# First attention's logits over all 128 rows of the array, with zero-padded queries

## What was changed

For every unit GpSimd makes a second pair of query copies, Qz: one holds the queries with the rows of the second sub-head multiplied by zero, the other those with the rows of the first multiplied by zero. The logits' products take all 128 rows of K as weights and one of the two copies as the moving operand. So each step has four products over the whole array, where it had two pairs of products on half of it. A semaphore (qw) holds the first logits of a unit until its copies are made. Qz has two buffers, and a unit's copies wait until the logits of the unit two before are done. Two more columns of constants hold the masks.

```diff
@@ -475,7 +475,7 @@
     nident = sb("nident", (128, 128), BF16)
     Qn2 = sb("Qn", (128, 4, 128), BF16)
     Qn = [flat(Qn2[:, 2 * i:2 * i + 2, :]) for i in range(2)]
-    lneps, lntiny, mhalf, shiftb, mone = (cst[:, i:i + 1] for i in range(5))
+    lneps, lntiny, mhalf, shiftb, mone, upper, lower = (cst[:, i:i + 1] for i in range(7))
 
     s1 = contextlib.ExitStack()
     W3 = [sb(f"w3_{n}", (128, NCH, D), BF16, s1) for n in "qkv"]
@@ -506,6 +506,7 @@
     zz = sb("zz", (128, 2, 128), F32, s2a)
     yt = [sb(f"yt{i}", (128, 2, 128), BF16, s2a) for i in range(3)]
     cu = [sb(f"cu{i}", (128, 12), F32, s2a) for i in range(2)]
+    Qz = [sb(f"Qz{i}", (128, 2, QA), BF16, s2a) for i in range(2)]
     s2a.close()
     qb = [sb(f"qb{i}", (128, QT), BF16, s2) for i in range(QB_RING)]
     qp = [sb(f"qp{i}", (128, QT), BF16, s2) for i in range(QB_RING)]
@@ -625,8 +626,8 @@
     v_own, p_own = sem("v_own"), sem("p_own")
     qz, qz_r = sem("qz"), sem("qz_r")
     nid_v, z_po, wo_v, rows_v = (sem(n) for n in ("nid_v", "z_po", "wo_v", "rows_v"))
-    qn, s_d, s_g, s_l, s_s, s_a, s_p, s_e, s_y = (
-        sem(n) for n in ("qn", "s_d", "s_g", "s_l", "s_s", "s_a", "s_p", "s_e", "s_y"))
+    qn, qw, s_d, s_g, s_l, s_s, s_a, s_p, s_e, s_y = (
+        sem(n) for n in ("qn", "qw", "s_d", "s_g", "s_l", "s_s", "s_a", "s_p", "s_e", "s_y"))
     yev, zz_po, rms_v, yt_po = (sem(n) for n in ("yev", "zz_po", "rms_v", "yt_po"))
     bg_mm, bg_ev = sem("bg_mm"), sem("bg_ev")
     g3, qb_a, p_ev, ro_w, ro_po = (sem(n) for n in ("g3", "qb_a", "p_ev", "ro_w", "ro_po"))
@@ -773,19 +774,20 @@
                           stop=True).then_inc(bg_mm, 1)
 
         def step_l(s):
-            h, qsl = qa_unit(s // NKS)
+            h, _ = qa_unit(s // NKS)
             if s >= 2:
                 pe.wait_ge(s_s, s - 1)
                 if on_pe(s):
                     pe.wait_ge(s_p, (s - 2) // 2 + 1)
+            if s % NKS == 0:
+                pe.wait_ge(qw, s // NKS + 1)
             for jj in range(2):
                 j = 2 * (s % NKS) + jj
-                js, cs = slice(128 * j, 128 * (j + 1)), slice(QA * jj, QA * (jj + 1))
-                pe.matmul(pL[2 * (s % 2)][:, cs], K[0:64, h, js], Q[0:64, h, qsl], start=True,
-                          stop=True, tile_position=(0, 0))
-                m = pe.matmul(pL[2 * (s % 2) + 1][:, cs], K[64:128, h, js], Q[64:128, h, qsl],
+                keys, cs = K[:, h, 128 * j:128 * (j + 1)], slice(QA * jj, QA * (jj + 1))
+                pe.matmul(pL[2 * (s % 2)][:, cs], keys, Qz[s // NKS % 2][:, 0, :], start=True, stop=True)
+                m = pe.matmul(pL[2 * (s % 2) + 1][:, cs], keys, Qz[s // NKS % 2][:, 1, :],
                               start=jj == 0 or not on_pe(s), stop=not on_pe(s),
-                              tile_position=(64, 0), skip_group_check=on_pe(s))
+                              skip_group_check=on_pe(s))
             m.then_inc(s_l, 1)
 
         def step_a(s):
@@ -973,6 +975,9 @@
             own[0] += 1
 
         ve.memset(bass.AP(Vb.tensor, Vb.offset + 128, [list(Vb.ap[0]), [HB * VB, 16], [VA, HA]]), 1.0)
+        for rows, val in ((slice(0, 64), 1.0), (slice(64, 128), 0.0)):
+            ve.memset(cst[rows, 5:6], val)
+            ve.memset(cst[rows, 6:7], 1.0 - val)
         ve.memset(lneps, LN_EPS)
         ve.memset(lntiny, 1e-30)
         ve.memset(mhalf, -0.5)
@@ -1442,6 +1447,13 @@
             po.tensor_tensor(Qn[u % 2], Q[:, h, qsl], col_bc(gs[:, h:h + 1], QA),
                              OP.mult).then_inc(qn, 1)
 
+        def make_qw(u):
+            h, qsl = qa_unit(u)
+            if u >= 2:
+                po.wait_ge(s_l, NKS * (u - 1))
+            po.tensor_tensor(Qz[u % 2][:, 0, :], Q[:, h, qsl], col_bc(upper, QA), OP.mult)
+            po.tensor_tensor(Qz[u % 2][:, 1, :], Q[:, h, qsl], col_bc(lower, QA), OP.mult).then_inc(qw, 1)
+
         def y_scale(u):
             y, c = Yt[u % 2], cu[u % 2]
             r1, r2 = (every(y[:, i, :], 128, VA, 2) for i in range(2))
@@ -1495,6 +1507,8 @@
         make_qn(0)
         make_qn(1)
         po.wait_ge(evac, n_grp1)
+        make_qw(0)
+        make_qw(1)
         for ap, val in ((lora[0][0:96, :], 1.0), (lora[0][96:128, :], 0.0), (lora[1][0:96, :], 1.0),
                         (lora[1][96:128, :], 0.0), (sel[0:96, :], 0.0), (sel[96:128, :], 1.0)):
             done(po.memset(ap, val))
@@ -1520,6 +1534,7 @@
                                  in_=w_cols(di["WvB"], 512 * hf, 512)).then_inc(d_w[4 + hf], 16)
             if s >= 0 and k == 5 and s // NKS + 2 < NUA:
                 make_qn(s // NKS + 2)
+                make_qw(s // NKS + 2)
 
         def add(g):
 
```

## The computation

```
q = (x @ Wq.T).reshape(b, n, H, 2, DH).transpose(0, 2, 3, 1, 4)     # H = 8, DH = 64, n = 2048
k = (x @ Wk.T).reshape(b, n, H, 2, DH).transpose(0, 2, 3, 1, 4)
q1, q2 = (q[:, :, 0], q[:, :, 1]);  k1, k2 = (k[:, :, 0], k[:, :, 1])
L1 = jnp.einsum('bhnd,bhmd->bhnm', _l2norm(q1), _l2norm(k1)) * cos_scale
L2 = jnp.einsum('bhnd,bhmd->bhnm', _l2norm(q2), _l2norm(k2)) * cos_scale
G = jnp.tanh(delta_gain * (L1 - L2))
A1 = softmax(L1 + G);  A2 = softmax(L2 - G)
attn = A1 - lambda_full * A2
y = attn @ v      # then an RMS norm over the head's 128 channels, and the output projection
```

## The kernel as it stood

| What | us |
| --- | --- |
| Measured, median of 3 | 1625.76 |
| The profiled execution's own time | 1630.33 |
| Span in its trace (slowest core) | 1628.8 |
| TensorE busy (share of the span) | 1504.6 (92%) |
| ScalarE busy | 1224.5 (75%) |
| VectorE busy | 1077.9 (66%) |
| GpSimd busy | 516.1 (32%) |
| Logits' products, lines 784 and 786, 1024 each, pairs overlapping: sums | 198.2 and 200.4 |
| Difference products, line 805, 1024 | 196.2 |
| Value products, line 818, 4096 | 308.6 |

### One profiled run, no edit

One profiled execution on the slowest core, in us unless ns is written; L12 is line 12 of the kernel. 1 busy time (PEld: TensorE's weight loads), 2 busy tenths in 40 slices (PEclk: granted clock), 3 DMA queues, 4 the chain that ended last, 5 costly groups with the idle time before them and its releaser, 6 DMA issues.

```text
span 1628.8 us, 44437 instructions; the slowest of 8 cores (1613.9 to 1628.8 us)
## 1 busy us (share of the span) xinstructions
PE 1504.6 (92%) x13312; PEld 759.9 (47%) x13312; DVE 1077.9 (66%) x1971; ACT 1224.5 (75%) x1872; POOL 516.1 (32%) x993
## 2 busy tenths in 40 slices
PE   2899988889999999999999999999999999999998
PEld 1344434545555555555554555543334343444443
DVE  3474558878878778788887887865654645434355
ACT  1775739989999999999998999941246777878840
POOL 3110003434544444444444444453510312000001
PEclk9999989999999999999999999999999999999999
DMA  9714104320111201111111211166131243221324
GB/s 183 134 53 104 53 7 102 88 58 13 46 40 33 57 15 46 39 33 40 34 33 52 46 45 39 33 102 87 40 69 28 52 74 88 63 86 40 109 72 142
DMA packets 135063, 100.87 MB, mean 62 GB/s; under 512 B 101923, under 2 KB 120483, under 8 KB 134838
## 3 DMA queue, kind: packets, MB, share of 16 engines
q1 hardware_dynamic: 118518, 83.16, 19.9%
q0 software_dynamic: 16320, 14.88, 6.8%
HBM read 67.79 MB, written 17.83 MB: 53 GB/s over the span
## 4 chain that ended last, share of the span: by engine, by line
PE 74%; ACT 8%; issue 7%; DVE 5%; DMA 4%; POOL 1%; SPq 1%; ACTq 0%; DVEq 0%; POOLq 0%
PE pY L818 12%; PE pL L784 9%; PE pqk L687 8%; PE pD L805 6%; PE pYb L943 5%; PE pS L919 5%; PE pL L793 4%; PE pS L879 4%; PE pB L738 3%; PE pB L766 3%; PE pBc L879 3%; PE pBb L879 3%; ACT E L1368 2%; ACT xn L1403 2%; ACT Gt L1360 2%
## 5 line engine op out<-in xcount | busy, mean ns | idle before, releaser
L1192 DVE TENSOR_TENSOR Sx<-pL,Gt 128x512 f32<-128x512 f32 x512 | 351.6, 687 | 143.2 <-PE pL L786 105.9
L1403 ACT ACTIVATE xn<-pS 128x1024 bf16<-128x1024 f32 (+1 forms) x320 | 276.8, 897 | 80.3 <-PE pS L921 69.5
L1360 ACT ACTIVATE Gt<-pD 128x512 bf16<-128x512 f32 x512 | 307.0, 600 | 33.3 <-PE pD L805 25.2
L818 PE MATMUL pY<-V,E 128*128 128x129 bf16 x4096 | 308.6, 221 | 10.7 <-DVE Yt L1202 1.5
L818 PEld LDWEIGHTS pY<-V,E 128*128 128x128 bf16 x4096 | 259.2, 98 | 96.2 <-issue 48.0
L1373 ACT ACTIVATE E<-Sx 128x1024 bf16<-128x1024 f32 x256 | 272.0, 1062 | 14.2 <-DVE Sx L1194 13.7
L784 PE MATMUL pL<-Q,K 64*128 64x256 bf16 x1024 | 198.2, 273 | 21.1 <-ACT E L1368 10.4
L805 PE MATMUL pD<-Qn,K 128*128 128x256 bf16 x1024 | 196.2, 273 | 16.3 <-ACT Gt L1360 13.9
L786 PE MATMUL pL<-Q,K 64*128 64x256 bf16 x1024 | 200.4, 276 | 0.0
L1194 DVE TENSOR_TENSOR Sx<-pL,Gt 128x512 f32<-128x512 f32 x256 | 173.7, 679 | 0.0
L1370 ACT ACTIVATE E<-Sx 128x512 bf16<-128x512 f32 x256 | 162.6, 635 | 0.7 <-DVE Sx L1192 0.7
(11 more groups left out here) (226 smaller groups left out, 2377.7 us busy)
## 6 DMA issues: line engine op xcount, KB each, us to landing
x<-xN SPq DMA_DIRECT2D x32, 512.0 KB, 5.7
x<-x SPq DMA_DIRECT2D x32, 512.0 KB, 3.3
out<-x SPq DMA_DIRECT2D x16, 512.0 KB, 2.9
x<-fker SPq DMA_DIRECT2D x3, 2048.0 KB
x<-WoT SPq DMA_DIRECT2D x2, 2048.0 KB
qp<-qb SPq DMA_DIRECT2D x128, 32.0 KB, 1.8
w_q<-WqT POOLq DMA_DIRECT2D x2, 1024.0 KB, 25.3
w_k<-WkT POOLq DMA_DIRECT2D x2, 1024.0 KB, 41.8
```

What stands on the lines that cost most here:

```text
L818: m = pe.matmul(pY[sg][:, VA * b:VA * (b + 1)], E[s % E_RING][:, sg, jj, 128 * b:128 * (b + 1)], V[:, 2 * k + jj, VA * h:VA * (h + 1)], st ...
L1192: m = ve.tensor_tensor(sx[:, 0, :], pL[2 * (s % 2)][:, :], gt[:, :], OP.add)
L1360: ac.activation(Gt[r % G_RING][:, :], pD[:, :], AF.Tanh).then_inc(s_g, 1)
L1403: ac.activation(EB[s % EB_RING][:, :, q0:QT], pS[s % 2][:, :, q0:QT], AF.Exp, scale=0.125, bias=EXPB_SHIFT).then_inc(b_e, 1)
```

## On the chip

The edit cost 1.1% of the run time.

The changed kernel takes 1642.66 us, the median of three runs (1640.17 to 1646.65), against 1625.58 us before, the median of four (the three runs above and one more): 1.0106 times as long, 95% interval 1.008 to 1.0132. That is 17 us, with an interval of 13 to 21 us. Two further executions, of 1689.76 and 1832.48 us, are left out, because the cores of one die show a granted clock of 0.82 to 0.95 in them where the others show 0.99. In the profiled execution, which took 1642.66 us, the slowest core spans 1641.1 us, and the mean of the eight cores' spans went from 1620.7 to 1635.0 us.

The account below looks back on a forecast made before the run. The prediction took TensorE alone to bound the first attention. It added 3 to 8 us for lost concurrency less switches, up to 5 us for hidden switches and about 1.3 us for copies, expecting 1631 us, between 1619 and 1644.

Parts of the forecast that it names:

- Lost concurrency against saved switches: First attention, TensorE: four full products minus saved switches add 0.005 to 0.015 us a step, 3 to 8 us.
- the held logits: Where TensorE waits for ScalarE to free the logits' bank, the switch was hidden; four products cost up to 5 us more.
- GpSimd's copies: GpSimd makes two a unit, 0.614 us per product, off the path except the first unit's, about 1.3 us once.
- The way to faster: TensorE weights load fully behind neighbours and tighter order shortens engine waits: some 0.02 us a step, about 1615 us, chance 0.20.

## Looking back

### Why the prediction was right, and which term was too small

The prediction was 1631 us, between 1619 and 1644, with slower as the likeliest side (0.53). The kernel is 1.06% slower (0.8 to 1.3%), at 1642.66 us against 1625.58 us. So the side and the mechanism were right, but the 17 us are over three times the 5 us of the forecast's middle, and the time lies near the upper end of the range.

**The main cause.** Two products of 64 rows ran at the same time on the two halves of the array; four full products must run one behind another. That costs 104.3 us over the first attention: in each of 510 steps of 256 keys the four products that make the logits span 329 ns from the first start to the last, where they spanned 125 ns. What was to pay for it, the switches into and out of half-array products that are no longer needed, gave back 84.0 us: 55.7 us on the way out, from the logits to the product behind them, and 28.3 us on the way in, from the difference product before them. The distances between the starts of all other products gave back 6.6 us more, and 13.7 us remain in the mean of the cores: the stage, from its first to its last difference product, went from 829.7 to 843.4 us. Changing only the products, without the query copies, made it 842.8 us long; making only the copies left the kernel at 0.9999 of its time.

**Lost concurrency against saved switches: right, a little small.** The prediction read a switch as about 0.1 us on either side of the pairs and the full products as 0.107 to 0.11 us each, and so 5 to 15 ns more a step, 3 to 8 us. The switch measured 95 ns in and 93 ns out, the full products 109 to 110 ns, and steps whose logits are hardly ever held take 16 to 17 ns more (steps 4 and 6 of each eight, in the median from the last difference product to the product behind the logits: 530 to 546 and 527 to 544 ns). Over the stage, 104.3 us less 510 times 188 ns are 8.4 us. The forecast of 5 to 15 ns was the difference of two sums read to 0.01 us each, so some of its closeness is luck.

The Trainium skill, on the page "TensorEngine Tiling (Array Packing)", section "Key Properties", says that changing the tiling mode drains the engine. The trace agrees that a change of mode, here between the whole array and its two halves, costs time: 95 and 93 ns. That the engine drains for it no run here shows.

**The step that was too small: the held logits.** The prediction saw that where TensorE waits for ScalarE the switch was hidden in the wait, and priced this at up to 5 us, because the list of waits shows 42 of them in 370 steps, 7.9 us in all (at its own 0.1 us, 42 in 370 is 5.8 us in 512 steps). By the distances between starts, the logits begin more than 25 ns later than in the median in 179 of 510 steps before, and in 201 after; 0.1 us in 179 steps is already 18 us. The list counts idle time only, and a product counts as busy for some 0.27 us although the next may follow after 0.11 us, so a hold has to be longer than that overlap before it shows. In one held step before, the logits start 0.38 us behind the last difference product (697.87 against 697.49 us); unheld they start 0.205 us behind it, switch included, and only 0.11 us counts as idle. When held logits start does not depend on their products: in odd steps they wait for the exp on ScalarE of the step two before, and start 144 ns after its end in both kernels. In such a step the missing switch saves nothing and the four products cost in full: from the logits' start to the product behind them, 0.32 us became 0.44 us. This left 39 ns a step, 20 us in all, of the way in unpaid (28.3 us instead of 510 times 95 ns, 48 us). The prediction took TensorE alone for the limit, busy for 190.69 us of a 200 us stretch; the same line of the profile has ScalarE busy for 189.49 us, nearly as much.

The traces show that this hold is what kept the gain back. On the way in the even steps, which do not wait for that exp, gave back 84 ns each and the odd ones 27 ns; in every eighth step, held in nearly every case, the way in takes 380 ns in the median with the switch and without it. Leaving out half of the sums and exps behind the logits only shortened the hold, and the changed kernel's stage stayed 16.2 us longer than that of the old one with the same cut. When the odd steps were also made without the wait for that exp, the distance fell to 2.2 us, and the odd steps gave back 90 ns each on the way in, the even ones 84 as before. In that pair TensorE was busy for less of the time in the old kernel (465 of 500 us) than in the changed one (480), and distances elsewhere took up another 9.5 us, so the 2.2 us are not TensorE's price alone; in the distances around the logits themselves the changed kernel was 11.7 us behind, against 28.5 us with the shortened hold.

**GpSimd's copies: right.** They were put off the path but for about 1.3 us once. With the copies alone the kernel took 0.9999 of its time (0.999 to 1.0009), and the stage of the changed kernel begins 0.4 us later. The copies end some 7 steps before their logits, not 9, which changes nothing, and for the first unit 1.2 to 1.4 us before. In the changed kernel the first logits of a unit, which stand behind the wait for the copies, come 28 ns later than with the full products on uncopied queries, 1.8 us in 64 units, for a reason that is not shown; the stage is 0.6 us longer for all of it.

**The way to faster: it did not come.** It needed weights loading fully behind their neighbours and shorter waits between the engines. The first held, since full products follow one another at 109 ns. Distances elsewhere shortened by 6.6 us, and the way out gave 109 ns a step where a switch is 93, some 8 us; together that is less than the 20 us that the way in left unpaid. These 15 us, which the sum had not taken off, are why the time stayed inside the range although the held logits cost four times what it allowed. As an estimate, without them the kernel would have taken some 1658 us, outside it: that part is luck.

The prediction put the first attention at 55% of the span; it is 51% (830.1 of 1628.8 us), and no term rests on it. What stays open is how the rest of the 17 us between the measured times splits: the stage accounts for 13.7 us of it in the mean of the cores, in one profiled execution, and the interval of the 17 us begins at 13.

### What to carry to other kernels

Half-array pairs are worth what their concurrency saves less one switch on each side; here four products of 256 columns lose 204 ns a step when they are made one behind another, and two switches are 188 ns. A switch that fell inside a wait cost nothing here, and taking it away gave nothing back (380 ns on the way in with it and without it): before counting a saving in every step, count the steps in which the instruction is held there. Read such holds from the distances between starts, not from idle time, where products are pipelined and recorded longer than the distance between them.

### What the hardware showed that was not expected

The two products of a pair on the two halves begin 3 to 6 ns apart in five of six pairs, and 16 to 18 ns in the others. 64-row pairs of 256 columns follow each other at 108 to 120 ns, little more than the 109 to 110 ns of single full products. Rows of zeros in the moving operand hardly change the time (842.8 us for the stage with full queries, 843.4 us with padded ones). A wait can also be hidden by a switch: with half of the sums and exps behind the logits left out, holds stood out in 72 of 510 steps with the switch and in 193 without it.
